# Down product of a ternary feed-forward layer: fewer early weight signs, GpSimd's weight sums at other places, VectorE's early sums of p in two pieces

## What was changed

- Of the next block's eight early down signs (h = 0), six are staged and taken in the down product. The last two (tiles 3 and 7 of the block) are staged and taken in the two sets behind it, i mod 8 = 6 and 7.
- GpSimd makes three of the four `down_sums` of h = 0 behind set 7 of a block and the fourth behind set 1; of those of h = 1, one behind set 3, and three behind set 6, which wait for VectorE's last sum of p. Before, all four of h = 0 stood behind set 7, those of h = 1 behind sets 2, 4, 5 and 6.
- VectorE's early sums of p (j = 0 and 1) in the last set of a block: all four of j = 0 stay before the addition `v_c22`, all four of j = 1 go behind the multiplication `v_p22`. Before, all eight stood ahead of that addition.
- The eight tiles WD are separate buffers, with some buffers at other addresses; the rows of x are staged one tile earlier. In the first block the signs and GpSimd's operations keep their order.

```diff
-            for _j in DOWN_ORDER:
+            for _j in DOWN_ORDER[:6]:
                 plan(L_WD, (_i + 3 + _j, 0), "s")
...
-    if b:
-        return [(NB * b + DOWN_ORDER[s], 1)]
-    if i < 2:
-        return [(DOWN_ORDER[4 + 2 * i + k], 0) for k in range(2)]
-    return [(DOWN_ORDER[2 * i - 4 + k], 1) for k in range(2)]
+    if b == 0:
+        at = 4 + 2 * i if i < 2 else 2 * i - 4
+        return [(DOWN_ORDER[at + k], int(i >= 2)) for k in range(2)]
+    late = [(NB * b + DOWN_ORDER[s], 1)]
+    return late + [(NB * b + DOWN_ORDER[6 + s], 0)] if s < 2 else late
...
                 if s == 7 and b + 1 < LAST:
-                    for j in range(4):
+                    for j in range(3):
                         down_sums(b + 1, j, 0)
-                if 1 <= b < LAST and s in (2, 4, 5):
-                    down_sums(b, (2, 4, 5).index(s), 1)
-                if 1 <= b < LAST and s == 6:
+                if b == 0 or b == LAST:
+                    continue
+                if s == 1:
+                    down_sums(b, 3, 0)
+                if s == 3:
+                    down_sums(b, 0, 1)
+                if s == 6:
 
                     gpsimd.wait_ge(v_ps4, 4 * b + 4)
-                    down_sums(b, 3, 1)
+                    for j in range(1, 4):
+                        down_sums(b, j, 1)
...
+            def rows_sums(b, j):
+                rows_s1(b, j)
+                rows_s3(b, j)
+                rows_s2(b, j)
+                rows_s4(b, j)
...
-                    if ends_block(i) and (i + 2) // NB < LAST:
-                        for j in range(2):
-                            rows_s1((i + 2) // NB, j)
-                        for j in range(2):
-                            rows_s3((i + 2) // NB, j)
-                            rows_s2((i + 2) // NB, j)
-                        for j in range(2):
-                            rows_s4((i + 2) // NB, j)
+                    sums_of_p = ends_block(i) and (i + 2) // NB < LAST
+                    if sums_of_p:
+                        rows_sums((i + 2) // NB, 0)
                     vector.wait_ge(pe_p5, i + 1)
                     vector.wait_ge(s_silu, gates + 4)
                     vector.wait_ge(s_r7, i + 1)
                     vector.tensor_add(TGP[1], bank(0), r7[:]).then_inc(v_c22, 1)
                     vector.wait_ge(v_c22, i + 1)
                     times_gate(2 * pair + 1, 1, TGP[1]).then_inc(v_p22, 1)
+                    if sums_of_p:
+                        rows_sums((i + 2) // NB, 1)
                     vector.wait_ge(pe_p4, i + 1)
...
                         down_seed_y(b, n)
-                        if n in (5, 6):
-                            wd(i + 3 + DOWN_ORDER[3 * n - 13], 0)
...
-                            for j in DOWN_ORDER[3 * n - 12:3 * n - 10]:
+                            for j in DOWN_ORDER[2 * n - 8:2 * n - 6]:
                                 wd(i + 3 + j, 0)
```

More of the change, by code:

```diff
@@ L58 @@
         plan(L_WO, (_e, _h), "s")
+DOWN_ORDER = (0, 4, 1, 5, 2, 6, 3, 7)
 FIRST_SETS = {3: (-2, 0), 4: (-1, 0), 5: (-2, 2), 6: (-1, 2)}
+for _h in range(2):
+    plan(L_X, (0, _h), "x")
 for _t in range(NT):
     for _h in range(2):
-        plan(L_X, (_t, _h), "x")
+        if _t + 1 < NT:
+            plan(L_X, (_t + 1, _h), "x")
     if _t in FIRST_SETS:
@@ L70 @@
     plan(L_A, (0, _part), "s")
-DOWN_ORDER = (0, 4, 1, 5, 2, 6, 3, 7)
 for _j in DOWN_ORDER[:4]:
@@ L99 @@
             plan(L_A, (_i + 2, 1), "s")
-        plan(L_WD, _down[0], "s")
+        if _down:
+            plan(L_WD, _down[0], "s")
         if _i + 2 < NW:
@@ L264, in build_nc @@
         P = at("P", [128, NB * T], F16, r3 + 24576)
-        WD = at("WD", [128, NB * D], F8, r3 + 40960)
         AP = [[at(f"A{i}{n}", [128, HALF], F8, r3 + 69632 + 4096 * i + 1024 * n)
@@ L277, in build_nc @@
         r5 = r4 + 16384
-        WT1, WT2, WT4 = (at(f"WT_{n}", [128, 4 * HALF], F8, r5 + 4096 * i)
+        WD = [at(f"WD{j}", [128, D], F8, r5 + 2048 * j if j < 7 else r3 + 40960)
+              for j in range(NB)]
+        WT1, WT2, WT4 = (at(f"WT_{n}", [128, 4 * HALF], F8, r3 + 43008 + 4096 * i)
                          for i, n in enumerate((1, 2, 4)))
-        SP4 = [at(f"SP4{j}", [128, 512], F16, (r3 + 63488, r5 + 12288)[j // 2] + 1024 * (j % 2))
+        SP4 = [at(f"SP4{j}", [128, 512], F16, (r3 + 63488, r3 + 55296)[j // 2] + 1024 * (j % 2))
                for j in range(4)]
@@ L310, in wd_part @@
         def wd_part(j, o):
-            return WD[:, (j % NB) * D + 512 * o:(j % NB) * D + 512 * o + 512]
+            return WD[j % NB][:, 512 * o:512 * o + 512]
         def wt_part(wt, j, h):
@@ L373, in signs, with down, rows @@
                 stage(L_A[i, part], src[2 * (i // 2 + 1) + part // 2, :, cols(part % 2)])
-            for t in range(NT):
+            def down(j, h):
+                stage(L_WD[j, h], fd[j * 128:(j + 1) * 128, cols(h)])
+            def rows(t):
                 for h in range(2):
                     stage(L_X[t, h], xn[t * 128:(t + 1) * 128, cols(h)])
+            rows(0)
+            for t in range(NT):
+                if t + 1 < NT:
+                    rows(t + 1)
                 if t in FIRST_SETS:
@@ L381, in sync_program @@
                     signs(i, part + 1)
-            def down(j, h):
-                stage(L_WD[j, h], fd[j * 128:(j + 1) * 128, cols(h)])
             for part in range(4):
@@ L397, in sync_program @@
                         signs(i + 2, 1)
-                    down(*of_set[0])
+                    if of_set:
+                        down(*of_set[0])
                     if i + 2 < NW:
@@ L410, in sync_program @@
                             signs(i + 2, part)
-                        for j in DOWN_ORDER:
+                        for j in DOWN_ORDER[:6]:
                             down(i + 3 + j, 0)
@@ L480, in sums @@
                 s4(i)
-            for i in range(3):
-                sums(i)
-            for j in range(4):
[L485 to L491, removed]
+            for i in range(NW):
                 sums(i)
                 b, s = i // NB, i % NB
+                if 2 <= i <= 5:
+                    down_sums(0, i - 2, 0)
+                if i == 6:
+                    down_sums(0, 0, 1)
+                    gpsimd.wait_ge(v_ps4, 4)
+                    for j in range(1, 4):
+                        down_sums(0, j, 1)
                 if s == 7 and b + 1 < LAST:
-                    for j in range(4):
+                    for j in range(3):
                         down_sums(b + 1, j, 0)
-                if 1 <= b < LAST and s in (2, 4, 5):
-                    down_sums(b, (2, 4, 5).index(s), 1)
-                if 1 <= b < LAST and s == 6:
+                if b == 0 or b == LAST:
[5 more added lines that the diff above has]
+                if s == 6:
                     gpsimd.wait_ge(v_ps4, 4 * b + 4)
-                    down_sums(b, 3, 1)
+                    for j in range(1, 4):
+                        down_sums(b, j, 1)
         def tensor_program(tensor):
@@ L690, in d_mm @@
                                      P[:, k * T + 128 * t:k * T + 128 * t + 128],
-                                     WD[:, k * D + 512 * o:k * D + 512 * o + 512],
+                                     wd_part(k, o),
                                      start=(k == 0), stop=(k == NB - 1))
@@ L1226, in second_deviation, with wd @@
                                   bias=EPS[:, 1:2]).then_inc(s_s2, 1)
+            def wd(j, h):
+                if j >= NB and j % NB == 0:
+                    scalar.wait_ge(pe_d3, NB * (j // NB - 1) + 4 * h + 4)
+                sign(L_WD[j, h], WD[j % NB][:, HALF * h:HALF * h + HALF])
             def rows_out(t):
@@ L1260, in silu @@
                 scalar.activation(p_part(tile, half), src[:], AF.Silu).then_inc(s_silu, 1)
[L1262 to L1266, removed]
             def seed_y(i):
@@ L1349, in scalar_program @@
                     keep_p7(i + 1)
-                wd(*of_set[0])
+                if of_set:
+                    wd(*of_set[0])
                 if more and not apart:
```

## What the kernel has to compute

```
# layer 1: gated linear recurrence, then x = layernorm(x + ...)
# layer 2: the feed-forward part, D = 2048, H = 8192
xq = activation_quant(rms_norm(x))
g  = silu(xq @ sign(W_g).T)
u  = xq @ sign(W_u).T
p  = g * u
x  = layernorm(x + p @ sign(W_d).T)
```

## Baseline

| | before |
|---|---|
| time, median of 3 runs (lowest to highest) | 1725.75 us (1725.39 to 1729.01) |
| the profiled execution: time; span of its slowest core | 1726.26 us; 1724.7 us |
| spans of the eight cores | 1714.4 to 1724.7 us |
| TensorE matmul busy (share of the span) | 1666.8 us (97%) |
| VectorE busy | 876.3 us (51%) |
| ScalarE busy | 820.2 us (48%) |
| GpSimd busy | 755.1 us (44%) |
| mean granted TensorE clock, by core | 0.993 to 0.996 |

### Its profile

The page is one execution under the profiler, slowest core; times in us unless marked ns, Lnnn a source line. Parts: engine busy times, 40 slices in busy tenths (PEclk is TensorE's granted clock), DMA queues, the critical chain, the costliest instruction groups (busy, mean ns, idle before and its releaser), DMA issues.

```text
span 1724.7 us, 25595 instructions; the slowest of 8 cores (1714.4 to 1724.7 us)
## 1 busy us (share of the span) xinstructions
PE 1666.8 (97%) x8144; PEld 769.3 (45%) x8144; DVE 876.3 (51%) x1253; ACT 820.2 (48%) x1018; POOL 755.1 (44%) x492
## 2 busy tenths in 40 slices
PE   5999999999999989999999999999999999999998
PEld 2444444444444434444444444444444444444443
DVE  2444344335875376356337535733753663374367
ACT  1433333332446625654563564466366446635633
POOL 2000000000006976776584677658467656833610
PEclk9999999999999989999999999999999999999999
DMA  9866666651458935764673664556266456626704
GB/s 304 255 176 195 193 185 181 182 162 50 105 141 215 255 104 151 220 180 107 199 220 99 172 218 160 145 190 221 80 199 211 140 146 209 208 78 203 219 27 171
DMA packets 80194, 296.42 MB, mean 172 GB/s; under 512 B 9152, under 2 KB 9280, under 8 KB 79168
## 3 DMA queue, kind: packets, MB, share of 16 engines
q1 hardware_dynamic: 77760, 285.35, 55.9%
q0 software_dynamic: 2304, 9.44, 1.7%
HBM read 286.37 MB, written 8.39 MB: 171 GB/s over the span
## 4 chain that ended last, share of the span: by engine, by line
PE 81%; DMA 5%; issue 5%; DVE 5%; POOL 2%; ACT 1%; DVEq 0%; ACTq 0%; POOLq 0%; SPq 0%
PE PS L609 38%; PE PS L696 17%; PE PS L509 6%; PE PS L511 6%; PE PS L689 3%; PE PS L515 3%; PE PS L517 3%; PE PS L554 3%; DMA STG<-fd 2%; DMA XS<-xt 2%; PE PS L507 2%; DMA STG<-fu 1%; DVE AM L945 1%; DVE X L921 1%; DVE SP L1006 1%
## 5 line engine op out<-in xcount | busy, mean ns | idle before, releaser
L1029 DVE SCALAR_TENSOR_TENSOR X<-PS,RSD,X 128x512 f32<-128x512 f32 x336 | 241.8, 748 | 123.6 <-PE PS L696 117.5
L1211 ACT ACTIVATE A<-STG 128x1024 fp8e4<-128x1024 f32 x252 | 265.6, 1056 | 64.8 <-PE PS L609 48.6
L609 PE MATMUL PS<-XQ,S 128*128 128x512 f16 x992 | 236.0, 381 | 22.2 <-DVE PS L1107 19.0
L609 PE MATMUL PS<-XQ,A 128*128 128x512 f16 x976 | 230.8, 379 | 0.0
L609 PE MATMUL PS<-BT,A 128*128 128x512 f16 x976 | 229.2, 379 | 0.2 <-ACT PS L1288 0.2
L436 POOL TENSOR_TENSOR S<-AQ,AQ 128x1024 fp8e4<-128x1024 fp8e4 x1 | 3.8, 3762 | 506.7 <-ACT AQ L1211 506.7
L436 POOL TENSOR_TENSOR S<-A,A 128x1024 fp8e4<-128x1024 fp8e4 x61 | 122.4, 2006 | 213.1 <-ACT A L1211 213.1
L511 PE MATMUL PS<-XB,WT 128*128 128x512 bf16 x512 | 196.0, 383 | 0.0
L509 PE MATMUL PS<-XB,WT 128*128 128x512 bf16 x512 | 196.0, 383 | 0.0
L696 PE MATMUL PS<-WD,P 128*128 128x512 fp8e4 x672 | 165.3, 380 | 0.0
L609 PEld LDWEIGHTS PS<-XQ,S 128*128 128x128 fp8e4 x992 | 96.5, 98 | 143.0 <-issue 29.5
(11 more groups left out here) (118 smaller groups left out, 2245.7 us busy)
## 6 DMA issues: line engine op xcount, KB each, us to landing
STG<-fg SPq DMA_DIRECT2D x128, 512.0 KB, 5.0
STG<-fu SPq DMA_DIRECT2D x128, 512.0 KB, 5.2
STG<-fd SPq DMA_DIRECT2D x128, 512.0 KB, 5.7
STG<-wo SPq DMA_DIRECT2D x32, 512.0 KB, 8.2
STG<-wf SPq DMA_DIRECT2D x30, 512.0 KB, 7.1
STG<-wi SPq DMA_DIRECT2D x30, 512.0 KB, 6.3
STG<-wg SPq DMA_DIRECT2D x30, 512.0 KB, 8.4
XS<-xt POOLq DMA_DIRECT2D x16, 576.0 KB, 23.9
```

The source lines that it names most:

```text
L609: mm = tensor.matmul(bank(into), tile(weights, c), moving[:, :, c, :], start=(first and c == 0), stop=(c == 7), skip_group_check=True)
L1029: return vector.scalar_tensor_tensor(x2_part(t, o), bank(from_bank), RSD[:, t:t + 1], x2_part(t, o), ALU.mult, ALU.add)
L1211: scalar.activation(dst, STG[load % SLOTS][:], AF.Sign, saturate=False).then_inc(s_free, 1)
```

## Measured

The edit saved 0.89% of the run time.

| | before | after |
|---|---|---|
| time, median (lowest to highest) | 1725.57 us (1724.21 to 1729.01), 4 runs | 1711.51 us (1708.95 to 1918.87), 4 runs |
| ratio, with 95% interval | 1 | 0.9911 (0.9887 to 0.9934) |
| profiled execution: time; span of the slowest core | 1726.26 us; 1724.7 us | 1710.12 us; 1708.6 us |
| spans of the eight cores | 1714.4 to 1724.7 us | 1702.5 to 1708.6 us |
| TensorE matmul busy, slowest core | 1666.8 us | 1662.6 us |

The kernel became 14.1 us faster by the medians, and 15.4 us by the ratio.

What follows compares the result with a forecast made beforehand. The prediction took TensorE to bound the kernel, so only its idle time could be won: 12 us in six later blocks, 3 us in the first and 3 us of seeds, 18 us less, 1708 us; 1700 to 1720 us in 8 of 10 cases.

Steps and rivals of the forecast that it cites:

- In six later blocks p3 won't wait: 12 us: Ends of the six later blocks: with four sums ahead of the addition, done before p4 ends, p3 does not wait; 12 us less.
- The other four sums fit between p3 and d7, with half a microsecond to spare: Block ends: the four moved sums fit into 3.5 us of TensorE work between p3 and d7, about half a microsecond spare.
- The first block gives 3 us: End of the first block: the wait mostly moves to d2 and d7, p3's slower pace partly recovers; 3 us less.
- Six early signs bring 3 of the 6.7 us: Down product: six early signs instead of eight keep ScalarE nearer to its seeds; 3 of 6.7 us of waits won.
- The rival that was named: Late transfers from moved signs, and d2 and d7 delayed 4 us a block: 1736 us; slower by over 0.2% had 0.05.

## Looking back

### Why the prediction was right in time, and where a step of it failed

The prediction was 1708 us, 18 us less than before, in a range of 1700 to 1720 us; measured were 1711.51 us, 14.1 us less by the medians of all runs and 15.4 us less by the ratio.

**The main cause.** TensorE waits less for product p3 in the last set of each block: 2.0 us in all instead of 19.0. VectorE's sums of p stand ahead of the addition that p3 needs; a sum takes 0.41 us alone and up to 2.2 us while GpSimd is at work (a collision). In the change GpSimd is done with more of its work before those sums start: its last subtraction there, in the second block, starts 2.4 us after the set's second product and not 4.0 us. With GpSimd's new places alone (and the separate buffers and the earlier rows of x, which were not tried by themselves) p3's wait fell from 19.0 to 11.6 us, the stretch with the feed-forward blocks became 8.1 us shorter on the mean core, and the kernel some 9 us faster. Added to that, fewer early signs take 6.1 us off the slowest core and 2.9 us off the mean one, and the split, that is, four of VectorE's eight early sums moved behind the addition and its multiplication, takes 3.6 us; these shares come from one profiled execution each. The time that a VectorE sum loses is taken by GpSimd: with GpSimd's last subtraction put behind the sums, the same sum took 0.41 us instead of 2.03. The Trainium skill, page "SBUF — State Buffer", section "Who interferes with whom", says that a VectorE instruction with two inputs in SBUF contends with a GpSimd instruction that reads SBUF; by the summary of that page ("Summary: rules for kernel authors") the second of the two to issue blocks until the first finishes. The trace agrees: in the second block the sum started 0.26 us after the subtraction, took 2.03 us and ended 0.28 us after it, while the multiplication by the gate, with one input in PSUM, stays at 0.69 us beside the same subtractions.

**"In six later blocks p3 won't wait: 12 us."** Held: the wait there is zero, from 12.0 us. But the credit was given mainly to the split, with GpSimd's new order as a help. Alone, the split left 0.8 to 1.1 us of wait in each later block and made the kernel only 5 us faster; with the split taken out, the rest of the change still took the kernel to 0.9923 of its time.

**"The other four sums fit between p3 and d7, with half a microsecond to spare."** This step failed (d7 is the third product that the down product makes). The moved sums made d7 wait in each of the seven down products, 5.8 us in all on the slowest core, 0.79 us in the second block; with the collision taken away 0.36 us stay there. From the addition ahead of p3 to the last sum that d7 needs, VectorE's work takes 6.6 us with the four moved sums in it (766.33 to 772.89 us) and took 4.9 us without them (771.20 to 776.05 us). The four sums cost 1.7 us, as a sum that needs the one ahead starts 0.52 us after it, and that is 0.36 us more than there was room for. The other 0.43 us is the collision. The prediction allowed for one, asked only whether p3 would wait for it, and forgot that the delay is handed on through VectorE's queue to d7.

**"The first block gives 3 us."** From the last set of the first block to that of the second the kernel became 4.1 us faster, of which 0.9 us is a seed that no longer waits; that leaves 3.2 us, so this term was right in size. The estimate of 1 us at p3 and up to 4 us behind it met 2.04 us and 1.89 + 0.91 us, 2.1 us less than the 6.97 us before; 1.1 us is pace (the granted clock from 606 to 630 us was 0.93 instead of 0.79). Where p3 had taken 3.57 us, it took 1.89 us on four cores and 2.52 to 3.57 us on the others. One reading was wrong: not every sum collided in the first block before the change, one of the eight took 0.41 us.

**"Six early signs bring 3 of the 6.7 us."** The term was too small: all 6.7 us on the slowest core went. The seeds (ScalarE's copies from bank to bank, which TensorE needs) stood behind signs that waited up to 2.5 us for their transfers. Without two of the eight no seed waits on any core. The two moved signs did make transfers late in the sets behind each down product, as the prediction feared: on the slowest core ScalarE now waits 14.9 us in all for the up weights, which it did not before, and less for the down weights (7.7 instead of 19.1 us). But hardly any of it reached TensorE, whose waits for GpSimd's sums went from 2.5 to 3.0 us.

**The sum.** On the slowest core, in us: p3 17.0 less, seeds 6.7 less, d7 and d2 7.7 more, waits at the start of the kernel 3.4 more (22.5 and 0.5 against 19.6), other waits 1.0 more, busy time 4.2 less; 15.8 of the 16.1 us by which its span fell. Of the busy time 3.0 us lie in the first 100 us, where the waits rose, and only 1.1 us in the first block. The forecast missed the 5 us at d7 in the later blocks and had 3.7 us too little for the seeds. Up to the last set of the first block the changed kernel ran 1.4 us longer, which the change does not explain. That gives 18 - 4.9 + 3.7 + 0.2 - 1.4, some 15.6 us, beside the 16.1 us measured in the span. So the sum came out near the time because a term that was too large and one that was too small nearly cancelled, which is luck. The rival that was named, waits behind the multiplication in every block, is real in kind, at 0.8 to 1.0 us and not 4 us a block.

### What to carry to other kernels

When an operation is moved behind a critical one, write down the time of the whole queue of its engine up to the next thing that the bottleneck needs, with the steps as the trace shows them; a wait that is moved is won only as far as there is slack there. A VectorE operation with both inputs in SBUF is to be costed by what GpSimd does beside it, and moving GpSimd's work out of that stretch can bring more than shortening VectorE's own. An operation that may wait for a transfer must not stand ahead of a short copy that TensorE needs, in a queue that runs in order; look at it on all cores, since it may show on some alone.

### What the runs showed of the hardware that was not expected

- The clock of TensorE fell without one long wait. Before, it fell during an idle time of 6.97 us, to 0.50, the lower of its two levels (1.2 and not 2.4 GHz):

```profile
615.00:620.00 5.00, 0.00 (x0) 0.00 (x0) 5.00 (x5) 0.00 (x0) 4.60 (x4) 0.63 0.44 161
620.00:625.00 5.00, 4.07 (x10) 1.46 (x11) 3.16 (x6) 0.00 (x0) 0.00 (x0) 0.50 0.00 0
```

  After, the waits are 2.04, 1.89 and 0.91 us with products between them, and it still fell a little later:

```profile
620.00:625.00 5.00, 2.87 (x13) 0.97 (x11) 4.79 (x9) 0.57 (x1) 1.13 (x2) 1.00 0.00 0
625.00:630.00 5.00, 4.32 (x13) 1.68 (x14) 3.84 (x9) 0.94 (x2) 2.88 (x3) 0.66 0.00 0
```

  The granted clock is the third number from the end, 1.00 and then 0.66. It was not the same on all cores of this execution: with the same 2.04 us at p3 the clock from 606 to 630 us was 1.00 on cores 3, 6 and 7 and 0.93 on the other five. Why, no run here shows. The single waits of 1.90 us (before) and 0.79 us (after) in the second block left it at 1.00.
- Both engines lose in a collision, unequally: GpSimd's subtraction of 128x1024 took 2.28 instead of 2.00 us at the end of the second block before, VectorE's sum 2.23 instead of 0.41 us. That subtraction had started while an earlier sum was running; where it started first, as in the changed kernel at 762.73 us, it took 2.01 us, and the sum behind it 2.03 us.
- The cores of one execution differ by their transfers: the seeds' wait before was 6.7 us on core 5, 6.2 us on core 2, 4.6 us on core 7, 1.9 us on core 1 and not seen on cores 0, 3, 4 and 6, though all run the same program.
